# Half one's layer-one tail moved into steps five to seven, transfers spread over more batches, 39 expert blocks

## The chip, the cores and the metric

The kernel runs on one core of a Trainium2 chip. The metric is the device time of one execution in microseconds, the median of the runs.

## The reference, cut to what matters

Eight sequences of 256 tokens with 128 features go through one layer. Each is normalised, and then x + attention(xn) + ffn(xn) is written. The core of it:

```python
attn = softmax(causal(q @ k.T))                      # 16 heads of 64
adj  = clip(attn + eye, 0, 1); deg = adj.sum(-1)
for l in range(2):                                   # graph layers on the values
    h = (adj @ (feats @ gnn_w[l] + gnn_b[l])) / deg
    feats = gelu(h + feats)
out = layer_norm((attn @ v + feats @ lin_w + lin_b) @ Wo)
...
gates = sigmoid(xf @ Wg); vals, idx = top_k(gates, 2)   # 8 experts, 2048 tokens
routed = sum over the two experts of w * (silu(x @ We1) * (x @ We3)) @ We2
ffn = (shared + routed) / 3
```

## The kernel before, in words

The work is eight batches, one per sequence, each written out as a fixed order on every engine; semaphores tie the engines together. Each engine takes its instructions strictly in its own order. The batch kinds are first, second, mid (five of them) and last.

**Within a batch.** Sixteen heads go in eight pairs, a pair a step, in steps zero to seven. In step s TensorE transposes pair s-1 (`turn`, L1434), computes scores of pair s+1, values (`vh`), queries and keys of pair s+2, and layer one of pair s-1 (L1438). VectorE sets the diagonal of pair s (`set_diagonal`, L1003), masks pair s+1 and takes its maximum (`mask_scores`, `negmax` in L983) and splits queries and keys; ScalarE does exps, copies and tanhs. Behind the steps comes a tail per half (eight heads each): `norms` (L1011 to L1014), `scale_layer1` (L1020, L1022), gelu one (L797, with a table load ahead of it where exps came before), layer two (L1462, L1464), `weigh2` (L1470), `scale_weigh2` (L1177), `sum_layer2` (L1184), gelu two (L811), and then stacks and output products (L1477, L1367), split by `split_stack` (L995). `product_jobs` holds TensorE's order and the PSUM banks; ORDER and JOBS are made from it.

**GpSimd** in each batch finishes the sequence before (L612 to L618), adds biases to the values (`bias_v`, L666) and to gelu one's output (`bias_f1`, L674) and makes the value term of the output in three operations (`weigh_values`, L685, L687, L690), in the order bias_v(0), bias_v(1), bias_f1(0), weigh_values(0), bias_f1(1), weigh_values(1). `weigh_values` needs `norms_done`.

**Experts.** The first batch routes all 2048 tokens: `choose_best` in step seven, `choose_second` (L1074 to L1086) behind `scale_layer1(b, 1)`, then the rank product on TensorE (`rrank`, L1416) and `copy_ranks`. In the second batch VectorE counts blocks and fills slots, and GpSimd scatters the 16 token tiles to the expert blocks in DRAM, two indirect DMAs a tile (L623): 14 tiles ahead of bias_v(0), two at its end. The five mid batches carry eight of the 40 blocks of 128 tokens each: `bturn` (L1392), `bup` (L1396), `bdown` (L1401), each block one step behind the other; block n is turned in step n+1. SP loads a block's tokens and weights four ahead (`load_block`, L430 to L433) and stores its result. In the last batch GpSimd gathers all 16 tiles back (L630, 32 indirect DMAs) ahead of bias_v(0), and VectorE adds them to the seven earlier results (`combine`, L1166): four in steps four to seven, three at the end.

Of the kernel before, what the change touches and what calls it, by code (L numbers as in the profile page):

```python
# [48 lines left out]
BLOCKS = 40  # L49
MIDS = 5  # L50
PER_MID = BLOCKS // MIDS
BUFS = 4
KINDS = ("first", "second", "mid", "last")
It = namedtuple("It", "kind r")


def product_jobs(kind):

    jobs = []
    mid, first, more = kind == "mid", kind == "first", kind != "last"  # L60
    two = lambda what, n: [(what, 2 * n), (what, 2 * n + 1)]
    for s in range(PAIRS):
# [12 lines left out]
        if mid and s >= 1:  # L75
            jobs.append(("bturn", s - 1))
        if s == 0:
            jobs += [("gate_up", 0), ("up", 0)]
        if mid and s >= 2:
            jobs.append(("bup", s - 2))  # L80
# [4 lines left out]
        if mid and s >= 3:  # L85
            jobs.append(("bdown", s - 3))
# [5 lines left out]
    if mid:  # L92
        jobs += [("bturn", 7), ("bup", 6)]
    jobs += two("layer1", PAIRS - 1)
    if mid:
        jobs.append(("bdown", 5))
    jobs += two("layer2", 0)
    if mid:
        jobs.append(("bup", 7))
    jobs += two("weigh2", 0)  # L100
    if first:
        jobs.append(("rrank", 0))
    if mid:
        jobs.append(("bdown", 6))
    jobs += two("layer2", 1)
    if more:
        jobs.append(("x_turn", 0))
    if mid:
        jobs.append(("bdown", 7))
    jobs += two("weigh2", 1)  # L110
# [32 lines left out]
LINKS = {"first": 38, "second": 20, "mid": 8, "last": 15}  # L143

once_in = lambda kind, n: tuple(n if k == kind else 0 for k in KINDS)
COUNTS = {

    "qk": PAIRS, "vh": PAIRS, "scores": H, "turn": H, "layer1": H, "gate_up": 1, "up": 1,
    "down": 1, "layer2": 4, "weigh2": 4, "stack": PAIRS, "x_turn": 1, "out": PAIRS, "out_turn": (0, 1, 1, 1),
# [8 lines left out]
    "weigh2_scaled": 4, "layer2_sum": 2, "y_normed": (0, 1, 1, 1), "y_var": (0, 1, 1, 1), "xa_done": 1,  # L158
# [3 lines left out]
    "v_biased": 2, "values_out": 2, "f1_biased": 2, "y_rstd": (0, 1, 1, 1), "result_done": (0, 1, 1, 1),  # L162
    "pool_chain": (2, 3, 3, 3),

    "result_left": (0, 1, 1, 1),

    "bturn": once_in("mid", PER_MID), "bx_copied": once_in("mid", PER_MID), "bup": once_in("mid", PER_MID),
    "btanh_done": once_in("mid", PER_MID), "bsilu_made": once_in("mid", PER_MID),
    "bhid_made": once_in("mid", PER_MID), "bdown": once_in("mid", PER_MID), "by_copied": once_in("mid", PER_MID),

    "rturn": once_in("first", 4), "rgates": once_in("first", 2), "rrank": once_in("first", 1),
# [3 lines left out]
    "slots_set": once_in("second", 1), "rank_copied": once_in("first", 1),  # L175
# [6 lines left out]
def place_of(b):  # L182
    return {"first": 0, "second": 1, "last": MIDS + 2}.get(b.kind, 2 + (b.r or 0))

# [6 lines left out]
def made_until(name, b):  # L191

    first, second, mid, last = (per(name, k) for k in KINDS)
    if b.kind == "first":
        return 0
    if b.kind == "second":
        return first
    if b.kind == "mid":
        return first + second + b.r * mid
    return first + second + MIDS * mid + {"last": 0, "end": last}[b.kind]  # L200


def build(nc, x, gamma_in, Wq, Wk, Wv, gnn_w, gnn_b, lin_w, lin_b, Wo, gamma_out,
# [6 lines left out]
    with ExitStack() as ctx:  # L210
# [176 lines left out]
        def _(sp):  # L387
# [37 lines left out]
            def load_block(b, n):  # L425
                need(sp, b, "bdown", n - BUFS + 1)
                k = b.r * PER_MID + n
                e = sp.value_load(block_e[0:1, k:k + 1], min_val=0, max_val=EXPERTS - 1)
                u, landed = n % BUFS, once[f"blk{n % BUFS}"]
# [6 lines left out]
            def store_block(b, n):  # L436
                need(sp, b, "by_copied", n + 1)
                sp.dma_start(ys_rows[b.r * PER_MID + n], yb[:, n % BUFS]).then_inc(once[f"ys{n % BUFS}"], 16)
# [4 lines left out]
            sp.wait_ge(once["scattered"], 16 * 2 * TILES)  # L443
# [102 lines left out]
        def _(pool):  # L546
# [154 lines left out]
            for r in range(MIDS):  # L701
                batch(It("mid", r))
# [876 lines left out]
```

## Time and profile before

| | |
|---|---|
| runs shown | 686.58, 684.45, 686.45 us, median 686.45 |
| profiled execution | 688.92 us, its span 686.8 us |
| TensorE busy | 557.8 us (81%) |
| VectorE, ScalarE, GpSimd busy | 489.9, 435.9, 303.1 us |
| chain that ended last, by engine | PE 44%, DVE 22%, POOL 11%, ACT 11%, issue 10% |
| mean granted TensorE clock | 0.944 |

In the rows, PE is TensorE and PEld its weight loads, DVE VectorE, ACT ScalarE, POOL GpSimd, SP SyncE (SPq its queue). A granted clock of 1.00 is 2.4 GHz, 0.5 is 1.2 GHz. Idle time in square brackets stands ahead of the instruction, with what ended it. Busy times of TensorE are modelled at their ends.

### The profile page before, as it was taken

How to read it: one execution, taken by the hardware profiler on the slowest of the kernel's cores; microseconds unless marked ns; L12 is line 12 of the kernel's file. 1: busy time of each engine (PE TensorE's matmuls, PEld its weight loads, DVE VectorE, ACT ScalarE, POOL GpSimd, SP SyncE). 2: the span in 40 equal slices, each digit the busy share in tenths (PEclk: the TensorE clock that was granted, in tenths of full speed). 3: DMA queues.
4: the chain of work that ended last, by engine and by line, in shares of the span. 5: the costliest groups of instructions: out<-in, count | busy, mean ns of one | idle time of the engine just before them, and what ended most of it. 6: DMA issues, size and time to landing. Idle time of an engine off the chain costs nothing.

```text
span 686.8 us, 13935 instructions
## 1 busy us (share of the span) xinstructions
PE 557.8 (81%) x4591; PEld 501.4 (73%) x4591; DVE 489.9 (71%) x1521; ACT 435.9 (63%) x1250; POOL 303.1 (44%) x205
## 2 busy tenths in 40 slices
PE   4689569880889978999789987999789997996373
PEld 3578458770688977899688986899688986885262
DVE  4598997742777678766877679766877679646565
ACT  4578437781369855788459864687459875696141
POOL 4624741477932066111911057111821148277871
PEclk9899979996899999999999999999999999999697
DMA  8300000111031312113030312213040220043001
GB/s 238 143 9 1 1 0 2 43 51 32 0 94 46 94 34 86 44 41 96 9 112 16 89 41 69 59 40 93 9 116 9 74 63 12 14 108 80 17 1 31
DMA packets 48389, 36.37 MB, mean 53 GB/s; under 512 B 5952, under 2 KB 46016, under 8 KB 48064
## 3 DMA queue, kind: packets, MB, share of 16 engines
q1 hardware_dynamic: 45984, 30.77, 15.3%
q0 software_dynamic: 2048, 4.20, 2.2%
q8 instruction: 38, 0.62, 0.4%
q10 hardware_dynamic: 288, 0.52, 0.2%
q14 instruction: 31, 0.25, 0.1%
HBM read 26.17 MB, written 9.31 MB: 52 GB/s over the span
## 4 chain that ended last, share of the span: by engine, by line
PE 44%; DVE 22%; POOL 11%; ACT 11%; issue 10%; DMA 1%; POOLq 0%; SPq 0%; DVEq 0%
PE psum L1367 6%; POOL rows L630 5%; PE psum L1396 4%; PE psum L1369 4%; PE psum L1368 4%; POOL xs L623 4%; DVE h L1022 4%; PE psum L1434 3%; DVE h L1184 3%; PE psum L1477 3%; PE psum L1462 3%; PE psum L1505 2%; PE psum L1438 2%; ACT work L749 2%; PE psum L1439 2%
## 5 line engine op out<-in xcount | busy, mean ns | idle before, releaser
L749 ACT ACTIVATE work<-work,negmax 128x128 f32<-128x128 f32 (+1 forms) x256 | 114.6, 455 | 24.0 <-DVE negmax L983 23.9
L666 POOL TENSOR_TENSOR h<-vh,b_row 128x1024 f32<-128x1024 f32 x16 | 35.9, 2249 | 157.2 <-ACT vh L759 157.2
L1462 PE MATMUL psum<-et,f 128*64 128x256 f32 x256 | 52.0, 469 | 53.7 <-ACT f L797 53.7
L1003 DVE COPY_PREDICATED work<-ident,D 128x512 f32<-128x512 uint32 x64 | 47.1, 736 | 23.5 <-issue 23.5
L1462 PEld LDWEIGHTS psum<-et,f 128*64 128x64 f32 x256 | 22.2, 160 | 56.3 <-issue 56.3
L823 ACT CAST of_t_hi<-psum 128x512 fp32r<-128x512 f32 x64 | 37.4, 588 | 37.8 <-PE psum L1477 37.8
L995 DVE TENSOR_TENSOR of_t_lo<-psum,of_t_hi 128x512 fp32r<-128x512 f32 x64 | 43.8, 687 | 24.0 <-ACT of_t_hi L823 23.6
L1438 PE MATMUL psum<-vh,et 128*128 128x130 f32 x256 | 51.5, 283 | 8.6 <-ACT vh L759 5.6
L754 ACT COPY et<-psum 128x384 f32<-128x384 f32 x128 | 56.2, 502 | 2.0 <-PE psum L1434 2.0
L1434 PE MATMUL psum<-ident,work 128*128 128x128 f32 x384 | 52.5, 273 | 3.5 <-DVE work L1003 3.4
L1022 DVE TENSOR_TENSOR h<-l,h 128x1024 f32<-128x1024 f32 x16 | 36.4, 2276 | 25.7 <-POOL h L666 25.2
L612 POOL TENSOR_TENSOR rstd<-var_eps,minus_half 128x2 f32<-128x2 f32 x8 | 5.7, 712 | 110.1 <-DVE var_eps L924 110.1
L674 POOL TENSOR_TENSOR h<-f,b_row 128x1024 f32<-128x1024 f32 x16 | 39.6, 2478 | 32.3 <-ACT f L797 32.3
L980 DVE CUSTOM_DVE_ANT_0 work<-psum,mask 128x256 f32<-128x256 f32 x128 | 53.7, 419 | 0.0
L990 DVE TENSOR_TENSOR qk_lo<-psum,qk_hi 128x384 fp32r<-128x384 f32 x64 | 35.4, 553 | 25.5 <-ACT qk_hi L741 25.3
L797 ACT ACTIVATE f<-h 128x1024 f32<-128x1024 f32 x16 | 16.9, 1057 | 56.3 <-DVE h L1022 56.2
L1367 PE MATMUL psum<-of_t_hi,o_w_lo 128*128 128x256 f32 x128 | 41.4, 324 | 13.7 <-DVE of_t_lo L995 13.7
L749 ACT ACTIVATION_READ_ACCUMULATOR work<-work,negmax 128x1 f32 x256 | 50.7, 198 | 0.0
L1439 PE MATMUL psum<-vh,et 128*128 128x130 f32 x256 | 49.8, 276 | 0.0
L1440 PE MATMUL psum<-vh,et 128*128 128x130 f32 x256 | 49.7, 276 | 0.0
L816 ACT COPY work<-psum 128x512 f32<-128x512 f32 x32 | 18.8, 588 | 47.9 <-PE psum L1464 47.9
L1438 PEld LDWEIGHTS psum<-vh,et 128*128 128x128 f32 x256 | 39.1, 192 | 13.7 <-issue 9.7
(230 smaller groups left out, 1967.3 us busy)
## 6 DMA issues: line engine op xcount, KB each, us to landing
blk<-in_L_ffn_We SPq DMA_DIRECT2D x120, 128.0 KB, 2.2
xb<-xs SPq DMA_DIRECT2D x40, 64.0 KB, 1.8
ys_rows<-yb SPq DMA_DIRECT2D x40, 64.0 KB, 1.9
xs<-f SPq DMA_DIRECT2D x2, 1024.0 KB, 7.2
x_in<-in_L_attn_x SPq DMA_DIRECT2D x8, 128.0 KB, 2.2
res<-yx SPq DMA_DIRECT2D x7, 128.0 KB, 1.8
blk<-res SPq DMA_DIRECT2D x7, 128.0 KB
out<-blk SPq DMA_DIRECT2D x7, 128.0 KB
```

What stands on the lines that cost most here:

```text
L749: nc.scalar.activation(e, e, ACT.Exp, bias=negmax[:, h, t:t + 1], scale=1.0, accum_out=D[:, h, t:t + 1]).then_inc(sem["exp_done"], 1)
L754: nc.scalar.copy(et[:, h, :], src[:, 0:3 * P]).then_inc(sem["et_copied"], 1)
L980: V.tensor_tensor_reduce(ex[:, h % 4, 1:3, :].rearrange("p k j -> p (k j)"), src[:, P:3 * P], mask1[:], 1.0, MASKED, ALU.add, ALU.max, mx[ ...
L995: V.tensor_tensor(of_t[1][:, p % STACKS, :], bank("stack", p, b.kind), plain(of_t[0][:, p % STACKS, :]), ALU.subtract).then_inc(sem["stack ...
L1003: V.copy_predicated(ex[:, r:r + 2, 0:3:2, :], ident[:].bitcast(U32).unsqueeze(1).unsqueeze(1).to_broadcast([P, 2, 2, P]), bc(D[:, 2 * p:2 ...
L1022: V.tensor_tensor(h1[:, :, hs, :], weighed, h1[:, :, hs, :], ALU.add).then_inc(sem["layer1_sum"], 1)
L1367: pe.matmul(out, a_at(a[1]), b_at(b[0]), start=start, stop=False)
L1434: ins = pe.transpose(dst[:, k * P:(k + 1) * P], ex[:, i % 4, k, :], ident[:])
L1438: pe.matmul(dst[:, 0:VHW], et[:, i, 0:P], vh[:, 0, i, :], start=True, stop=True)
L1439: pe.matmul(dst[:, VHW:2 * VHW], et[:, i, P:2 * P], vh[:, 0, i, :], start=True, stop=False)
L1440: ins = pe.matmul(dst[:, VHW:2 * VHW], et[:, i, 2 * P:3 * P], vh[:, 1, i, :], start=False, stop=True)
L1462: pe.matmul(dst[rows, at:at + T * P], f1[:, 0, h, :], et[:, h, 0:2 * P], start=True, stop=False)
```

## The change

- Blocks: 39 in place of 40. The batch kinds become first, second, third, mid (four) and last; the third carries seven blocks, one step later than a mid batch (its first `bturn` is in step two).
- VectorE: `norms` is cut into `norm_layers` (the reciprocal of layer one's sums, now linked) and `norm_values` (the other three operations). Half one has both in step five and `scale_layer1` in step six; half two has `norm_values` behind `scale_layer1`. `choose_second` goes behind the last stack split of the first batch. `split_stack(b, 0)` goes ahead of `sum_layer2(b, 1)`.
- ScalarE: gelu one of half one goes into step seven, ahead of that step's block copies and of the copies of the last pairs.
- GpSimd: weigh_values(0) goes between bias_v(0) and bias_v(1), in all batches but the last. Scatters: 11 tiles ahead of bias_v(0) and three at the end of the second batch, two in the third behind `finish`. Gathers: 13 tiles ahead of bias_v(0) in the last batch, three at its end.
- TensorE: `rrank` goes from the first batch's tail into step zero of the second, and `copy_ranks` with it.
- The last batch's `combine`: 0 in step seven, 1 behind `sum_layer2(b, 0)`, 2 and 3 between the stack splits, the others at the end.
- SP: in the third batch the result is stored first, then SP waits for all scatters and loads four blocks.

```diff
-BLOCKS = 40
-MIDS = 5
-PER_MID = BLOCKS // MIDS
+BLOCKS = 39
+MIDS = 4
+PER_MID = 8
+IN_THIRD = BLOCKS - MIDS * PER_MID
+RUN = {"third": (IN_THIRD, 1), "mid": (PER_MID, 0)}
+def block_at(kind, stage, s):
+    many, lag = RUN.get(kind, (0, 0))
+    n = s - stage - lag
+    return [n] if 0 <= n < many else []
...
+    bturn = lambda s: [("bturn", n) for n in block_at(kind, 1, s)]
+        if s == 0 and second:
+            jobs.append(("rrank", 0))
...
-    if first:
-        jobs.append(("rrank", 0))
...
+            def run_blocks(b, first_loads):
+                many = RUN[b.kind][0]
+                if not first_loads:
+                    for n in range(BUFS):
+                        load_block(b, n)
+                leave_result(b, place_of(b) - 1, place_of(b) * 16)
+                if first_loads:
+                    sp.wait_ge(once["scattered"], 16 * 2 * TILES)
+                    for n in range(BUFS):
+                        load_block(b, n)
+                next_x(b, place_of(b) + 1)
...
-                    scatter(range(14))
+                    scatter(range(11))
+                if b.kind == "third":
+                    scatter(range(14, TILES))
...
-                    gather(0, "gathered_a")
-                    gather(TILES // 2, "gathered_b")
+                    gather(range(13), "gathered_a")
...
-                bias_v(0)
-                bias_v(1)
...
+                bias_v(0)
+                if b.kind != "last":
+                    weigh_values(0)
+                bias_v(1)
                 bias_f1(0)
-                weigh_values(0)
+                if b.kind == "last":
+                    weigh_values(0)
                 bias_f1(1)
                 weigh_values(1)
                 if b.kind == "second":
-                    scatter(range(14, TILES))
+                    scatter(range(11, 14))
+                if b.kind == "last":
+                    gather(range(13, TILES), "gathered_b")
...
+                    if s == 7:
+                        gelu1(b, 0)
...
-                gelu1(b, 0)
...
-            def norms(b, hf, link):
+            def norm_layers(b, hf, link):
...
-                V.reciprocal(rG[:, hs], l1[:, hs, :, 2 * DH])
+                link(V.reciprocal(rG[:, hs], l1[:, hs, :, 2 * DH]))
+
+            def norm_values(b, hf, link):
...
                 link(V.reciprocal(rD[:, hs], D[:, hs]))
...
-                    if s == 6:
-                        norms(b, 0, link)
+                    if s == 5:
+                        norm_layers(b, 0, link)
+                        norm_values(b, 0, link)
...
+                    if s == 6:
+                        scale_layer1(b, 0, link)
...
+                    if last and s == 7:
                         dve.wait_ge(once["res_loaded"], 16 * (B - 1))
-                        dve.wait_ge(once["gathered_a"], 16 * TILES)
-                    if last and s >= 4:
-                        combine(b, s - 4, link)
-
-                    if s == 7:
-                        scale_layer1(b, 0, link)
-                        if first:
-                            choose_best(b, link)
+                        dve.wait_ge(once["gathered_a"], 16 * 2 * 13)
+                        combine(b, 0, link)
+                    if first and s == 7:
+                        choose_best(b, link)
...
-                norms(b, 1, link)
+                norm_layers(b, 1, link)
                 scale_layer1(b, 1, link)
-                if first:
-                    choose_second(b, link)
+                norm_values(b, 1, link)
...
+                split_stack(b, 0)
                 sum_layer2(b, 1)
-                split_stack(b, 0)
...
                 for p in range(2, 8):
+                    if last and p in (3, 4):
+                        combine(b, p - 1, link)
                     split_stack(b, p)
+                if first:
+                    choose_second(b, link)
```

## Rows read from the trace of the kernel before

**Rows 1.** Windows of two mid batches: length, busy us (count) of each engine, PEclk, DMA.

```profile
280.20:358.20 78.00, 70.90 (x608) 64.96 (x607) 57.84 (x176) 54.91 (x162) 26.05 (x13) 0.98 0.20 59
...
514.60:590.50 75.90, 69.43 (x608) 63.85 (x605) 57.08 (x176) 54.98 (x161) 26.93 (x13) 1.00 0.12 36
```

**Rows 2.** The list of waits, whole span: total us, times, longest.

```profile
PE psum L1462 <- ACT f L797: 53.7, 15, 16.0
...
DVE h L1022 <- POOL h L666: 25.2, 2, 15.8
...
PE psum L1416 <- DVE rows L1080: 10.5, 1, 10.5
```

**Rows 3.** Windows inside one mid batch: its steps, and a stretch of its tail.

```profile
280.20:320.30 40.10, 39.52 (x336) 36.03 (x334) 27.18 (x129) 35.67 (x125) 4.38 (x4) 1.00 0.17 49
...
336.40:348.40 12.00, 10.07 (x81) 8.96 (x81) 10.43 (x12) 6.09 (x12) 10.08 (x5) 0.86 0.20 58
```

**Rows 4.** Timeline of VectorE in that batch: start us, us, what.

```profile
315.85 0.17 DVE L983 TENSOR_SCALAR negmax<-mx 128x4 f32<-128x4 f32 x1
...
316.32 0.18 DVE L1013 TENSOR_TENSOR mx<-l,negmax 128x16 f32<-128x16 f32 x1
316.54 0.17 DVE L1014 TENSOR_SCALAR mx<-mx 128x16 f32<-128x16 f32 x1
...
327.82 1.50 DVE L1013 TENSOR_TENSOR mx<-l,negmax 128x16 f32<-128x16 f32 x1
329.36 1.84 DVE L1014 TENSOR_SCALAR mx<-mx 128x16 f32<-128x16 f32 x1
331.11 1.21 DVE L1020 TENSOR_TENSOR l<-l,rG 128x1024 f32<-128x1024 f32 x1
332.36 2.82 DVE L1022 TENSOR_TENSOR h<-l,h 128x1024 f32<-128x1024 f32 x1
...
344.56 3.08 DVE L1184 TENSOR_TENSOR h<-h,f 128x1024 f32<-128x1024 f32 x1
```

**Rows 5.** Timeline of GpSimd in that batch.

```profile
329.24 1.92 POOL L685 TENSOR_TENSOR vh<-vh,mx 128x1024 f32<-128x1024 f32 x1
...
344.35 2.21 POOL L690 TENSOR_TENSOR l<-l,vh 128x1024 f32<-128x1024 f32 x1
```

**Rows 6.** Timeline of ScalarE in that batch.

```profile
324.50 1.28 ACT L797 ACT_TABLE_LOAD   x1
...
330.96 0.38 ACT L782 ACTIVATE bhid<-psum 128x256 f32<-128x256 f32 x1 [0.50 <-PE psum L1396]
335.21 1.06 ACT L797 ACTIVATE f<-h 128x1024 f32<-128x1024 f32 x1 [3.87 <-DVE h L1022]
```

**Rows 7.** Timeline of TensorE in that batch.

```profile
336.41 0.66 PE L1462 MATMUL psum<-et,f 128*64 128x256 f32 x4 [3.26 <-ACT f L797]
```

**Rows 8.** Timeline of VectorE in the first batch.

```profile
64.87 1.43 DVE L983 TENSOR_SCALAR negmax<-mx 128x4 f32<-128x4 f32 x1
...
87.12 0.29 DVE L1078 TENSOR_REDUCE rows<-rows 128x16 f32<-128x128 f32 x1
87.44 2.12 DVE L1079 TENSOR_TENSOR rows<-rows 128x128 f32<-128x128 f32 x1
```

**Rows 9.** Timeline of GpSimd: the last scatter, and the end of `finish` in mid 0.

```profile
194.93 0.96 POOL L623 DMA_INDIRECT xs<-rows,slots  x1 [0.30 <-issue]
...
208.25 0.74 POOL L618 TENSOR_TENSOR yx<-yx,ffn 128x256 f32<-128x256 f32 x1
```

**Rows 10.** Groups of instructions by line, 115 to 680 us: busy us, mean ns, idle before.

```profile
L1396 PE MATMUL psum<-xb_t,blk 128*128 128x128 f32 x320 | 43.0, 277 | 0.0
```

**Rows 11.** Timeline of SP's queue: the last load of the first block.

```profile
199.52 0.38 SPq L433 DMA_DIRECT2D blk<-in_L_ffn_We  x1
```

**Rows 12.** The page's DMA issues: count, KB each, median us to landing.

```profile
blk<-in_L_ffn_We SPq DMA_DIRECT2D x120, 128.0 KB, 2.2
```

**Rows 13.** Timeline of TensorE in step two of mid 0.

```profile
213.79 0.27 PE L1392 MATMUL psum<-ident,xb 128*128 128x128 f32 x1
```

**Rows 14.** One line's instructions (L1166): ns min/median/max, first and last start us.

```profile
L1166 DVE SCALAR_TENSOR_TENSOR blk<-rows,weight,blk x28: 339/347/419, 619.6 to 676.7; 128x128 f32<-128x128 f32 x28
```

More of the change, by code:

```diff
@@ L140 @@
 }
-LINKS = {"first": 38, "second": 20, "mid": 8, "last": 15}
+LINKS = {"first": 40, "second": 22, "third": 10, "mid": 10, "last": 17}
 once_in = lambda kind, n: tuple(n if k == kind else 0 for k in KINDS)
+in_blocks = (0, 0, IN_THIRD, PER_MID, 0)
 COUNTS = {
     "qk": PAIRS, "vh": PAIRS, "scores": H, "turn": H, "layer1": H, "gate_up": 1, "up": 1,
-    "down": 1, "layer2": 4, "weigh2": 4, "stack": PAIRS, "x_turn": 1, "out": PAIRS, "out_turn": (0, 1, 1, 1),
+    "down": 1, "layer2": 4, "weigh2": 4, "stack": PAIRS, "x_turn": 1, "out": PAIRS, "out_turn": (0, 1, 1, 1, 1),
     "vh_copied": PAIRS,
@@ L174 @@
     "a_shift": once_in("first", 1), "ranked": once_in("first", 1),
[L175 removed]
+    "slots_set": once_in("second", 1), "rank_copied": once_in("second", 1),
     "combined": once_in("last", 7),
@@ L182, in place_of, with block_of @@
 def place_of(b):
-    return {"first": 0, "second": 1, "last": MIDS + 2}.get(b.kind, 2 + (b.r or 0))
+    return {"first": 0, "second": 1, "third": 2, "last": MIDS + 3}.get(b.kind, 3 + (b.r or 0))
+def block_of(b, n):
+    return n if b.kind == "third" else IN_THIRD + b.r * PER_MID + n
 def per(name, kind):
@@ L191, in made_until @@
 def made_until(name, b):
[L193 to L197, printed above, removed]
+    first, second, third, mid, last = (per(name, k) for k in KINDS)
     if b.kind == "mid":
-        return first + second + b.r * mid
-    return first + second + MIDS * mid + {"last": 0, "end": last}[b.kind]
+        return first + second + third + b.r * mid
+    return {"first": 0, "second": first, "third": first + second,
+            "last": first + second + third + MIDS * mid,
+            "end": first + second + third + MIDS * mid + last}[b.kind]
 def build(nc, x, gamma_in, Wq, Wk, Wv, gnn_w, gnn_b, lin_w, lin_b, Wo, gamma_out,
@@ L625, in scatter, with gather @@
                             in_=xnr[:, n], in_offset=None).then_inc(once["scattered"], 16)
-            def gather(first_tile, landed):
-                for n in range(first_tile, first_tile + TILES // 2):
+            def gather(some, landed):
+                for n in some:
                     for k in range(2):
@@ L829, in batch @@
             def batch(b):
-                mid, first, more = b.kind == "mid", b.kind == "first", b.kind != "last"
+                first, more = b.kind == "first", b.kind != "last"
+                bx = lambda s: [copy_bx(b, n) for n in block_at(b.kind, 1, s)]
+                btanh = lambda s: [block_tanh(b, n) for n in block_at(b.kind, 2, s)]
                 need(act, b, "norms_done", 0)
@@ L896, in _ @@
             batch(It("second", None))
+            batch(It("third", None))
             for r in range(MIDS):
@@ L1213, in batch @@
             def batch(b):
-                mid, first, last, more = b.kind == "mid", b.kind == "first", b.kind == "last", b.kind != "last"
+                first, last, more = b.kind == "first", b.kind == "last", b.kind != "last"
+                second = b.kind == "second"
+                bhidden = lambda s: [block_hidden(b, n) for n in block_at(b.kind, 2, s)]
+                by = lambda s: [copy_by(b, n) for n in block_at(b.kind, 4, s)]
                 link = linker(b)
-                second = b.kind == "second"
                 mask_scores(b, 0)
@@ L1306, in _ @@
             batch(It("second", None))
+            batch(It("third", None))
             for r in range(MIDS):
@@ L1552, in _ @@
             batch(It("second", None))
+            batch(It("third", None))
             for r in range(MIDS):
```

161 lines of the change are left out of this document (71 added, 90 removed).

## The prediction

> **What bounds the kernel now.** I read the windows by batch first. A batch with expert blocks lasts 78.0 us, and the one without a clock dip 75.9 [rows 1]. Then the waits: TensorE idles 53.7 us ahead of the second layer's products (L1462) until ScalarE's gelu, 10.5 us ahead of the rank product (L1416) until the router's arithmetic, and VectorE idles 25.2 us, in two waits, until GpSimd has biased the values (L666) [rows 2]. Then one middle batch (280.2 to 358.2) in two windows: in steps zero to seven TensorE is busy 39.52 of 40.10 us, so nothing off TensorE can shorten them; from 336.4 it is busy 10.07 of 12.00 at a granted 0.86 [rows 3]. The gain lies in the tail behind the steps.
>
> The tail's chain reads off four timelines. `norms(b, 1)` and `scale_layer1(b, 1)` on VectorE hold a 16-element product of 1.50 us and a 16-element affine of 1.84, where the same forms beside an idle GpSimd take under 0.2, and a sum that takes 2.82 [rows 4]. Each ends with a GpSimd operation: the affine starts at 329.36 and ends at 331.20, L685 runs from 329.24 to 331.16 [rows 4, 5]. So these VectorE forms and GpSimd's tensor operations exclude each other, and the waiting one goes next. Gelu one of half two therefore starts at 335.21, 3.87 us after ScalarE was free [rows 6], layer two starts at 336.41 after 3.26 us of idle TensorE [rows 7], and that stretch then runs partly at the lower clock of 1.2 GHz (0.86 is the mean with 2.4) [rows 3].
>
> **A middle batch after the change** (times on the trace of before). Half one's norms follow the last mask but one, a step (40.1 us by seven, 5.7 [rows 3]) ahead of the `negmax` at 315.85: 310.2 to 311.0. GpSimd's three value operations follow at 1.92, 1.9 and 2.21 [rows 5], so 311.0 to 317.2. Cost one: the last pair's `negmax`, due at 315.85 [rows 4], is a form that waited 1.43 us for a GpSimd operation in the first batch [rows 8]; it waits until 317.2, and the exps, transposes and copies behind it on ScalarE slip 1.3. Cost two: the table load and gelu one of half one, 1.28 + 1.06 [rows 6], now stand ahead of the last pair's transposed copies instead of behind them; layer one of the last pair slips 1.5. Against that, layer two no longer waits for that gelu. I put its start 0.2 later than before (from -0.6, if `negmax` slips free, to +1.5). VectorE's `scale_layer1(b, 0)`, moved to step six, puts the last diagonal off by 3.9 us; its transposes come a step later, so that is covered, with no reserve left.
>
> Gain: `norms(b, 1)` shrinks to one reciprocal, and the value work of half one is off GpSimd. A reciprocal, the product of 1.21 and a sum of the same size make 2.7 us, over by 330.1. Late next is ScalarE's own queue: the tanh of block 7, started at 330.96 before [rows 6], ends at 331.5. Gelu one then starts at 331.5 against 335.21 (-3.7). Layer two is then bound by TensorE's weigh2 and a block: 333.2 against 336.41 (-3.2). Without the idle stretch I expect no dip, which is worth 75.9 against 78.0 in whole batches and 1.7 us in this stretch (-4.9). Then one collision stays: the last `sum_layer2` took 3.08 us [rows 4] and still meets L690, which I place at 340.05 to 342.25; it ends at 343.4 against 347.64 (-4.2). Splitting stack 0 ahead of it takes out its place in the queue for the rest: **-4.6** per middle batch that dipped, three times, and -2.5 for the last one, which showed no dip [rows 1]. Bounds -2.5 (the dip comes anyway) and -7 (no collisions). Sum -16.3.
>
> **First batch.** `choose_second` leaves TensorE's way: 10.5 us of wait go [rows 2]. But GpSimd starts the value norms right behind `bias_v(0)`, some 8 us of work until `bias_v(1)` is done, and VectorE's `negmax`, both scalings and `attn_shift` go turn by turn with it; I place the last diagonal 8 us later and gelu one of half two only 1 us earlier. Layer two of half two then starts some 7 us earlier, bound by its own gelu, and the collision of the last sum with L690 leaves **-5** (bounds 0 and -10.5).
>
> **Second batch.** `choose_second`, twelve operations of 0.29 [rows 8] with their links (before, four of them waited for GpSimd, one to 2.12), now stands ahead of the first mask: +3.2. The rank product and its copy add 0.4. Three tiles fewer are six scatters at a pitch of 0.96 + 0.30 = 1.26 [rows 9], -7.6 on `bias_v(0)`. VectorE now waits for that in step six, ahead of the last diagonal, so transposes and layer one follow it, and `bias_v(1)` comes behind three value operations; 6.6 are left. Net **-3.0** (bounds -7.6 and +2).
>
> **Third batch.** One block fewer: L1396 alone is 43.0 / 40 = 1.1 us a block [rows 10], with its turn and down product about 1.4. The tail gives 4.6. But four scatters now stand behind `finish` (L618), which ends at 208.99 [rows 9]; the fourth ends at 214.2. Before, the last scatter ended at 195.89, the first block's last load was issued at 199.52 and landed about 2.2 later [rows 9, 11, 12]: 5.8 behind the scatter, now 220.0. TensorE reaches step two's `bturn` at 213.79 [rows 13], and everything behind it waits in its order: +6.2. The one step of lag covers part of the delay, not all. Net **+0.2** (bounds -6 and +3).
>
> **Last batch.** Six gathers fewer ahead of `bias_v(0)`, -7.5; but the last diagonal now waits behind it, and `combine(1)` stands ahead of `scale_weigh2`, beside GpSimd's value work. `combine` is four operations of 0.347 on two SBUF tiles [rows 14], seen only beside indirect DMAs: 1.4 at least; if it goes turn by turn like L1079, at 2.12 [rows 8], 8. I take 7, nearest to the forms with two SBUF inputs that waited. Two more combines between the stack splits cost 1.7 beyond VectorE's slack. Net **+1** (bounds -6 and +5).
>
> The Trainium skill ("SBUF — State Buffer", Who interferes with whom) says that a VectorE instruction with two SBUF inputs contends with a GpSimd instruction that reads SBUF, and that the one issued second fully blocks. The trace agrees for L1013 (1.50 us); no run here shows it for `combine`. By that rule the last batch is +1, without it about -4.
>
> **Sum.** -16.3 - 5.0 - 3.0 + 0.2 + 1.0 = -23.1. The profiled execution took 688.92 (span 686.8), so 665.8; the three runs shown have a median of 686.45, 2.5 lower, so 663.4.
>
> **Rivals.** *The turns cost less than I think*: value operations fall into gaps and the third batch's loads are there in time. For it: VectorE waits in steps two to five of a middle batch anyway. Against: `negmax` was caught in the one place where GpSimd ran beside it. Middle batches -7 each (-10 more) and the third without its stall (-6): 647. *Slower*: in step six `negmax`, the scaling and its sum each wait out a GpSimd operation, 1.43 + 1.9 + 2.2 = 5.5, and the gelu with its table load (2.34) pushes the last pair's copies: 7.8 on a TensorE that had no reserve there. It decides once the steps lose more than the 4.6 that the tail returns; at 3.2 over, seven batches give 709. Against: the last diagonal has 3.9 us of slack. *Nothing moves*: the tail is bound by the copies and splits behind weigh2, what gelu gains is given back at `sum_layer2`, and the stall eats the first batch's gain: 686.
>
> **How the numbers follow.** Forecast 0.70, turns cheaper 0.20, slower 0.07, nothing 0.03. A change within 0.3% (2 us) can't be told from none. Faster is forecast and cheap turns, 0.90; same 0.03; slower 0.07. The range goes from the cheap-turns case with the first batch at its bound as well (-5.5 more), 642, to the forecast with the dips of four batches kept (4 x 2.1) and the last batch at +5: 676.
>
> **What would show it.** Right: layer two's wait for gelu under 15 us in all; the dips of the middle batches gone, each near 73.5; one wait of some 6 us for block loads in the third batch; no wait ahead of the rank product; `negmax` near 1.4 us once a batch. Wrong: middle batches still at 78, or the last diagonal ending a TensorE wait in every middle batch.

## The result and the profile after

The changed kernel takes 669.33 us, the median of four runs (667.94 to 671.42); the kernel before, run beside it, takes 686.52. The ratio is 0.9748, with a 95% interval of 0.9719 to 0.9776. The forecast was 663.4 with a range of 642 to 676: the sign and the range hold, and the forecast gain of 23.1 us came to 17.2 in the medians and 20.9 between the two profiled spans (686.8 and 665.9).

The windows by batch of the kernel after, which answer to [rows 1] (length, busy us and count of each engine, PEclk, DMA): the first, second and third batch, a middle one, the last.

```profile
27.00:104.57 77.57, 68.22 (x544) 60.67 (x540) 68.44 (x236) 51.66 (x149) 35.50 (x19) 0.94 0.01 3
104.57:191.69 87.12, 63.29 (x508) 55.89 (x509) 54.54 (x189) 50.82 (x145) 54.33 (x41) 0.90 0.08 25
191.69:273.57 81.88, 70.32 (x595) 64.11 (x592) 54.46 (x173) 54.42 (x158) 29.70 (x17) 0.96 0.26 75
348.27:422.97 74.70, 69.90 (x608) 63.83 (x605) 55.40 (x176) 54.44 (x161) 25.39 (x13) 1.00 0.21 61
572.39:654.21 81.82, 60.15 (x472) 53.49 (x468) 59.16 (x159) 47.96 (x136) 57.06 (x45) 0.90 0.17 46
```

A batch is counted from one copy of y (L907) to the next. All four middle batches now take 74.7 at a granted clock of 1.00. Against the batches of before, in us:

| | first | second | third | middle, each | last | sum |
|---|---|---|---|---|---|---|
| before | 85.3 | 89.4 | 78.5 | 77.9, 78.3, 78.1, 75.9 | 84.6 | |
| after | 77.6 | 87.1 | 81.9 | 74.7 | 81.8 | |
| measured | -7.7 | -2.3 | +3.4 | -11.4 in all | -2.8 | -20.8 |
| forecast | -5.0 | -3.0 | +0.2 | -16.3 in all | +1.0 | -23.1 |

The list of waits of the kernel after (total us, times, longest) answers to [rows 2].

```profile
PE psum L1459 <- DVE work L1019: 24.3, 3, 13.8
DVE h L1042 <- POOL h L676: 21.4, 2, 10.7
...
PE psum L1426 <- DVE yb L1169: 8.9, 5, 1.8
...
PE psum L1415 <- DMA blk<-in_L_ffn_We: 6.7, 1, 6.7
PE psum L1530 <- DVE mx L996: 6.3, 8, 3.6
...
PE psum L1487 <- ACT f L813: 4.5, 2, 2.6
```

Layer two's wait for gelu fell from 53.7 us to 4.5, and the wait ahead of the rank product is gone. TensorE now waits for the last diagonal instead: 24.3 us at the transposes of the last pair (L1459; the longest, 13.8, in the second batch, another in the last), and 8.9 in five waits at a block's down product (L1426), which are the third and the four middle batches. The 3.6 us ahead of scores (L1530) stand in the second batch, behind `choose_second`. What ends those five is seen in the timelines of VectorE, then GpSimd and TensorE, in a middle batch; they answer to [rows 4, 5, 7].

```profile
381.41 2.16 DVE L1019 COPY_PREDICATED work<-ident,D 128x512 f32<-128x512 uint32 x1
...
384.90 0.72 DVE L999 TENSOR_SCALAR negmax<-mx 128x4 f32<-128x4 f32 x1
...
389.16 1.23 DVE L1042 TENSOR_TENSOR h<-l,h 128x1024 f32<-128x1024 f32 x1
390.31 2.70 DVE L1019 COPY_PREDICATED work<-ident,D 128x512 f32<-128x512 uint32 x1
...
410.84 2.35 DVE L1205 TENSOR_TENSOR h<-h,f 128x1024 f32<-128x1024 f32 x1
```

```profile
381.06 1.92 POOL L695 TENSOR_TENSOR l<-l,negmax 128x1024 f32<-128x1024 f32 x1
383.06 2.54 POOL L698 TENSOR_TENSOR l<-l,vh 128x1024 f32<-128x1024 f32 x1
...
389.81 2.61 POOL L676 TENSOR_TENSOR h<-vh,b_row 128x1024 f32<-128x1024 f32 x1 [4.21 <-ACT vh L775]
```

```profile
393.23 0.71 PE L1426 MATMUL psum<-blk,bhid 128*128 128x128 f32 x4 [1.78 <-DVE yb L1169]
```

The diagonal of pair six starts inside L695, which ends at 382.98, and takes 2.16 us; that of pair seven starts inside `bias_v`, which ends at 392.42, and takes 2.70. Each ends 0.6 behind the GpSimd operation. The copy of a block's result (L1169), queued behind it on VectorE, is what the down product waits for. `negmax` of the last pair takes 0.72 and not the 1.4 that the prediction gave as a sign of being right: the stretch of pair six's diagonal brings it to the end of L698 (383.06 to 385.60).

### The profile page after: what moved, and what is told of

Same layout as the page of the kernel before. It is cut to its first block, busy times and chain, and to the rows that moved or that the text cites. A ratio compares the mean times of both kernels' runs of the same rounds, so it can differ in the third digit from the quotient of the medians.

```text
span 665.9 us, 13886 instructions
## 1 busy us (share of the span) xinstructions
PE 555.8 (83%) x4578; PEld 499.7 (75%) x4578; DVE 479.0 (72%) x1518; ACT 434.0 (65%) x1248; POOL 298.6 (45%) x205
## 4 chain that ended last, share of the span: by engine, by line
PE 47%; DVE 22%; issue 11%; POOL 9%; ACT 7%; DMA 1%; SPq 1%; POOLq 0%; DVEq 0%; ACTq 0%
PE psum L1389 5%; PE psum L1420 4%; PE psum L1487 4%; POOL rows L639 4%; POOL xs L632 4%; PE psum L1391 3%; PE psum L1390 3%; PE psum L1495 3%; PE psum L1459 3%; PE psum L1502 3%; ACT work L765 3%; PE psum L1463 3%; DVE h L1205 2%; PE psum L1426 2%; PE psum L1465 2%
## 5 line engine op out<-in xcount | busy, mean ns | idle before, releaser
L1019 DVE COPY_PREDICATED work<-ident,D 128x512 f32<-128x512 uint32 x64 | 66.0, 1032 | 29.2 <-issue 29.0
L1459 PE MATMUL psum<-ident,work 128*128 128x128 f32 x384 | 54.3, 279 | 24.3 <-DVE work L1019 24.3
L676 POOL TENSOR_TENSOR h<-vh,b_row 128x1024 f32<-128x1024 f32 x16 | 37.4, 2342 | 79.6 <-ACT vh L775 79.5
L1459 PEld LDWEIGHTS psum<-ident,work 128*128 128x128 f32 x384 | 45.6, 145 | 26.2 <-issue 24.9
L1463 PE MATMUL psum<-vh,et 128*128 128x130 f32 x256 | 53.7, 292 | 12.2 <-ACT vh L775 10.0
L770 ACT COPY et<-psum 128x384 f32<-128x384 f32 x128 | 56.2, 500 | 10.1 <-PE psum L1459 10.0
L693 POOL TENSOR_TENSOR vh<-vh,mx 128x1024 f32<-128x1024 f32 x16 | 39.6, 2474 | 50.9 <-DVE mx L1034 50.9
L1011 DVE TENSOR_TENSOR of_t_lo<-psum,of_t_hi 128x512 fp32r<-128x512 f32 x64 | 43.4, 688 | 23.7 <-ACT of_t_hi L839 23.1
L1463 PEld LDWEIGHTS psum<-vh,et 128*128 128x128 f32 x256 | 40.6, 198 | 17.8 <-issue 14.9
L996 DVE CUSTOM_DVE_ANT_0 work<-psum,mask 128x256 f32<-128x256 f32 x128 | 53.7, 419 | 0.0
L1464 PE MATMUL psum<-vh,et 128*128 128x130 f32 x256 | 51.4, 284 | 0.0
L1465 PE MATMUL psum<-vh,et 128*128 128x130 f32 x256 | 51.3, 283 | 0.0
L775 ACT COPY vh<-psum 128x512 f32<-128x512 f32 x64 | 37.9, 593 | 18.3 <-PE psum L1391 18.3
L782 ACT COPY l<-psum 128x260 f32<-128x260 f32 x128 | 42.3, 379 | 9.0 <-PE psum L1465 9.0
L1487 PE MATMUL psum<-et,f 128*64 128x256 f32 x256 | 43.1, 399 | 4.5 <-ACT f L813 4.5
```

The costliest lines, as they stand in the source:

```text
L770: nc.scalar.copy(et[:, h, :], src[:, 0:3 * P]).then_inc(sem["et_copied"], 1)
L782: nc.scalar.copy(l1[:, h, :, :], src[:, 0:T * VHW].rearrange("p (t d) -> p t d", t=T)).then_inc(sem["layer1_copied"], 1)
L996: V.tensor_tensor_reduce(ex[:, h % 4, 1:3, :].rearrange("p k j -> p (k j)"), src[:, P:3 * P], mask1[:], 1.0, MASKED, ALU.add, ALU.max, mx[ ...
L1011: V.tensor_tensor(of_t[1][:, p % STACKS, :], bank("stack", p, b.kind), plain(of_t[0][:, p % STACKS, :]), ALU.subtract).then_inc(sem["stack ...
L1019: V.copy_predicated(ex[:, r:r + 2, 0:3:2, :], ident[:].bitcast(U32).unsqueeze(1).unsqueeze(1).to_broadcast([P, 2, 2, P]), bc(D[:, 2 * p:2 ...
L1459: ins = pe.transpose(dst[:, k * P:(k + 1) * P], ex[:, i % 4, k, :], ident[:])
```

## The experiments

All but one start from the changed kernel, whose ratio is 0.9748; the last three also carry edits of earlier ones. Batch lengths are read as above. The labels stand for their edits.

**diag_free.** GpSimd's second bias waits until the last diagonal is written.

```diff
                     need(pool, b, "vh_copied", 4 * hf + 4)
+                    if hf == 1 and b.kind in ("third", "mid"):
+                        need(pool, b, "diag_set", PAIRS)
```

> GpSimd's bias_v(1) waits for the last diagonal in the third and the four middle batches. Theory (the last diagonal is stretched by GpSimd's tensor operation beside it, and TensorE's wait of 1.78 us at L1426 in each of these batches is the price): the diagonal of pair seven falls from 2.70 to about 0.74 us, the mean of all diagonals from 1032 to below 850 ns, a middle batch from 74.7 to about 73.0, and the time from 669.3 to 661 to 663. Rival one (layer two's start is bound by ScalarE's copies of layer one anyway): the wait at L1426 goes and the middle batch stays at 74.7, 669. Rival two (bias_v(1), later, now holds up gelu one of half two): middle batches over 75.5, 672 or more.

Measured: 661.39 us, ratio 0.9657 (0.9628 to 0.9687), and a middle batch of 72.9, each of the four. VectorE's timeline of this kernel, the last two diagonals of a middle batch:

```profile
379.73 2.16 DVE L1021 COPY_PREDICATED work<-ident,D 128x512 f32<-128x512 uint32 x1
...
388.62 0.73 DVE L1021 COPY_PREDICATED work<-ident,D 128x512 f32<-128x512 uint32 x1
```

The last diagonal takes 0.73, TensorE's waits at the down product are gone, and the batch gains 1.8 us, the size of the wait. Both rivals fall. The mean of all diagonals is 877 ns, not under 850: pair six still meets L695.

**loads_early.** The last tiles are all scattered at the end of the second batch, and the third loads its first four blocks ahead of storing the result.

```diff
-                    scatter(range(14, TILES))
+                    pass
...
-                    scatter(range(11, 14))
+                    scatter(range(11, TILES))
...
-                if not first_loads:
-                    for n in range(BUFS):
-                        load_block(b, n)
-                leave_result(b, place_of(b) - 1, place_of(b) * 16)
                 if first_loads:
                     sp.wait_ge(once["scattered"], 16 * 2 * TILES)
-                    for n in range(BUFS):
-                        load_block(b, n)
+                for n in range(BUFS):
+                    load_block(b, n)
+                leave_result(b, place_of(b) - 1, place_of(b) * 16)
```

> All five last tiles are scattered at the end of the second batch, and SP loads the third batch's first four blocks ahead of storing the result. Theory (the third batch loses 6.7 us to the late loads and about 2 more to the lower clock that follows): the wait at L1415 falls below 0.5, the third batch goes from 81.9 to 74 to 75.5, the time to 661 to 663. Rival (four more scatters, 5.0 us at a pitch of 1.26, are exposed on GpSimd ahead of finish): the third batch keeps over 79, the time is 666 to 669.

Measured: 663.13 us, ratio 0.9687 (0.9661 to 0.9713). First TensorE's timeline of the changed kernel where it waits, then that kernel by windows in the same stretch, then the third batch of loads_early by windows:

```profile
210.55 0.45 PE L1415 MATMUL psum<-ident,xb 128*128 128x128 f32 x1 [6.68 <-DMA blk<-in_L_ffn_We]
```

```profile
207.20:214.00 6.80, 3.45 (x16) 3.48 (x17) 0.72 (x2) 1.87 (x7) 0.00 (x0) 0.50 0.66 184
```

```profile
193.03:266.77 73.74, 68.66 (x595) 62.33 (x592) 55.96 (x173) 53.96 (x159) 27.34 (x15) 1.00 0.29 83
```

The third batch goes from 81.9 to 73.7, and no wait for block loads is left. That is 8.2 us: the wait of 6.7, and 1.5 that are left for products at 1.2 GHz behind the idle stretch (3.45 us of busy TensorE at the granted 0.50 of the window, which would be some 1.7 less at 1.00). The four added scatters cost the second batch nothing that can be told (87.9 against 87.1).

**choose_back.** `choose_second` alone returns to the first batch's tail.

```diff
                 norm_values(b, 1, link)
+                if first:
+                    choose_second(b, link)
...
-                if first:
-                    choose_second(b, link)
                 if last:
```

> choose_second alone goes back into the first batch's tail, behind the second half's norms; the rank product stays in the second. Theory (the first batch's gain comes from this move; twelve operations of 0.29 us with links, some turn by turn with GpSimd): the first batch 77.6 plus 4 to 8, the second 87.1 less 3 (the 3.64 us that TensorE waits for the maximum at L1530), so plus 1 to 5 net, 670 to 674. Rival (the move only shifts a wait from one batch to the next; the first batch's gain is the overlap of half one's value work): first plus 3, second less 3 or more, 668 to 670.

Measured: 672.44 us, ratio 0.9817 (0.979 to 0.9844). The first batch takes 87.2 against 77.6, the second 83.6 against 87.1: net +6.1 in the profiled executions, +3.1 in the medians. VectorE's timeline of choose_back shows why the first batch loses more than I expected; the twelve operations, 3.2 us at the batch's end, take 10.1 here:

```profile
86.13 2.33 DVE L1097 TENSOR_TENSOR rows<-rows,rank 128x128 f32<-128x128 f32 x1
...
88.82 1.57 DVE L1099 TENSOR_TENSOR rows<-rows 128x128 f32<-128x128 f32 x1
90.42 1.99 DVE L1100 TENSOR_TENSOR rows<-rows 128x128 f32<-128x128 f32 x1
92.33 2.15 DVE L1102 TENSOR_TENSOR rows<-rows 128x16 f32<-128x16 f32 x1
```

So this move is the whole of the first batch's gain: without it the batch is slower than before (85.3). It gives 3.5 back in the second. (Kernels that share the changed first batch spread from 77.6 to 79.0.)

**combine_late.** `combine(1)` of the last batch goes between the stack splits.

```diff
                 sum_layer2(b, 0)
-                if last:
-                    combine(b, 1, link)
...
-                    if last and p in (3, 4):
+                    if last and p in (2, 3, 4):
```

> In the last batch combine(1) goes from behind the first layer-two sum to between the stack splits. Theory (it stands in VectorE's queue ahead of the scalings of half two while GpSimd's value work blocks it, 6.50 us against 1.25 alone): each combine takes 1.25, the last batch goes from 81.8 to 77 to 78, the time to 664.5 to 665.5. Rival (the same GpSimd operations then hold the scaling and the sum of half two, and gelu two is due no earlier): the last batch 81 or more, 668.5 to 669.5.

Measured: 667.69 us, ratio 0.9758 (0.9728 to 0.9788), no difference that can be told. VectorE's timeline of the changed kernel has the price of the place:

```profile
634.59 6.50 DVE L1187 SCALAR_TENSOR_TENSOR blk<-rows,weight,blk 128x128 f32<-128x128 f32 x4
...
646.22 1.25 DVE L1187 SCALAR_TENSOR_TENSOR blk<-rows,weight,blk 128x128 f32<-128x128 f32 x4
```

Moved, it takes 1.25, but the last batch falls only from 81.8 to 79.9. The last sum of layer two now starts inside GpSimd's last value add and takes 3.07 where it took 1.21, and TensorE's wait of 4.80 ahead of the output products becomes three that make 3.1. These products run partly at the lower clock in both kernels. Of 5.3 us of blocked VectorE, 1.9 had been on the path: the expectation was too high, and the rival nearer.

**gelu_back.** Gelu one of half one alone returns to the tail.

```diff
-                    if s == 7:
-                        gelu1(b, 0)
                     bx(s)
...
                 btanh(8)
+                gelu1(b, 0)
                 copy_l1(b, H - 2)
```

> Gelu one of half one alone goes back behind the last pair's block copies. Theory (its table load of 1.28 and itself of 1.06 us stand there ahead of the last pair's copies of layer one, as the prediction had it): layer two starts up to 2.3 us later, a middle batch goes from 74.7 to 76 to 77, the time from 669 to 676 to 686. Rival (the last diagonal held those copies up anyway, so ScalarE has the 2.3 us to spare): 74.7 and 668 to 670.

Measured: 685.12 us, ratio 0.9989 (0.9962 to 1.0015): the whole gain is gone with this one move. Two of its middle batches by windows, then the timelines of ScalarE, TensorE and VectorE at the start of a tail:

```profile
358.46:434.78 76.32, 69.97 (x608) 63.91 (x605) 56.66 (x176) 54.61 (x161) 24.98 (x13) 1.00 0.21 60
434.78:512.65 77.87, 71.51 (x608) 65.33 (x605) 56.67 (x176) 54.61 (x161) 24.99 (x13) 0.98 0.21 59
```

```profile
482.54 1.28 ACT L813 ACT_TABLE_LOAD   x1
483.83 1.06 ACT L813 ACTIVATE f<-h 128x1024 f32<-128x1024 f32 x1
```

```profile
485.03 0.66 PE L1486 MATMUL psum<-et,f 128*64 128x256 f32 x4 [1.15 <-ACT f L813]
```

```profile
485.75 2.66 DVE L1039 TENSOR_TENSOR l<-l,rG 128x1024 f32<-128x1024 f32 x1
```

The table load and the gelu stand ahead of the last copies of layer one, so layer two waits 1.15 and half two's scaling starts late, where it meets `bias_f1(0)` and takes 2.66. The batch loses 1.6 without a dip (76.3 against 74.7): 1.15 for that wait, and 0.45 more ahead of the output products (1.74 against 1.29). Three of four also dip, which costs another 1.6 with the same instructions. The first, second, third and last batch lose 1.7 to 2.7 each as well.

**weigh_back** and **norms_back** undo the value work's moves one at a time.

```diff
-                if b.kind != "last":
-                    weigh_values(0)
                 bias_v(1)
                 bias_f1(0)
-                if b.kind == "last":
-                    weigh_values(0)
+                weigh_values(0)
```

> GpSimd alone gets its old order back: half one's value work behind bias_f1(0), in all batches. The norms of half one stay in step five, those of half two behind the scaling. Theory of the prediction (with the value work of half one in the tail, half two's scaling, sum and layer-two sums meet it): a middle batch 74.7 plus 1.5 to 3, the time 678 to 690. Rival (what the tail loses, the last diagonals, now beside nothing but bias_v, give back; 1.8 us a batch): a middle batch 73.5 to 75, the time 660 to 670.

```diff
+                norm_values(b, 1, link)
                 scale_layer1(b, 1, link)
-                norm_values(b, 1, link)
```

> Half two's norm_values alone goes back ahead of its scaling. Theory (GpSimd is idle there now, so the three forms take 0.25, 0.18 and 0.17 us and a link each, 0.9 in all): a middle batch 74.7 plus 0.6 to 0.9, the time 669 plus 4 to 7. Rival one (they pull GpSimd's value work of half two forward into the scaling, as before): plus 2 to 3.3 a batch, 685 to 695. Rival two (gelu one of half two waits for something later): 668 to 670.

Measured: 673.0 us and 0.9793 (0.9748 to 0.9837) for the first, 670.82 and 0.9766 (0.9724 to 0.9807) for the second; middle batches of 74.8 (one of four dipped, 76.2) and 74.7. Neither is told from the changed kernel; the first lies between its two theories, the second is nearest its rival two. **value_old** undoes both together.

> The changed kernel with both moves of the value work undone together, each of which cost under 4 us when undone alone: GpSimd's value work of half one behind bias_f1(0), and half two's norm_values ahead of its scaling. Theory of the prediction (the two cover one another: only together do they bring back the product of 1.50 and the affine of 1.84 ahead of half two's scaling): a middle batch 74.7 plus 1.5 to 3.3, the time 680 to 692. Rival (gelu one's move is the gain, and the diagonals, free again, return what the norms take): a middle batch 74.7 to 75.5, 669 to 675.

Measured: 676.32 us, ratio 0.9854 (0.981 to 0.9897). Middle batches take 75.2, and 76.8 in the two that dipped, so in a middle batch the pair is worth 0.5 us and some steadiness against dips. In the medians it is worth 7.0 us, told from the changed kernel; the first and third batch lose as well (80.9 and 83.9 against 77.6 and 81.9). This lies between what the two theories said.

**gelu_alone** starts from the kernel before and moves two operations that belong together, half one's scaling and the gelu that reads its sum, in the middle batches only.

```diff
+                    if mid and s == 7:
+                        gelu1(b, 0)
                     if mid and s >= 1:
                         copy_bx(b, s - 1)
...
-                gelu1(b, 0)
+                if not mid:
+                    gelu1(b, 0)
...
-                    if s == 7:
+                    if s == (6 if mid else 7):
                         scale_layer1(b, 0, link)
```

> The kernel before with one part of the change alone, in the five middle batches: scale_layer1 of half one in step six and gelu one of half one in step seven. Blocks, transfers, norms and GpSimd's order stay as before. Theory (this move is what the middle batches gain by: without it they took 76.3, or 77.9 with a dip): a middle batch 74.5 to 75.5 without a dip against 75.9 or 78.0, the time 684.5 to 686.5 less 10 to 15, 670 to 676. Rival (the norms' forms of 1.50 and 1.84 beside the value work still hold gelu one of half two, as the prediction had it): a middle batch 77 to 78, 682 to 687.

Measured: 666.55 us, ratio 0.9717 (0.9678 to 0.9756), as fast as the whole change and below the 670 to 676 expected. A middle batch of it by windows:

```profile
420.68:494.30 73.62, 69.41 (x608) 63.80 (x605) 55.53 (x176) 54.66 (x160) 25.79 (x13) 1.00 0.22 62
```

All five middle batches take 73.6 to 73.7, none dips, and each beats the changed kernel's by 1.1. What the gelu sets free shows on GpSimd, whose `bias_f1(0)` waited 4.42 us for it in the kernel before (first line) and stands right behind `bias_v(1)` in gelu_alone; then gelu_alone's GpSimd, VectorE and TensorE, to be set beside [rows 4, 5, 7]:

```profile
326.92 2.37 POOL L674 TENSOR_TENSOR h<-f,b_row 128x1024 f32<-128x1024 f32 x1 [4.42 <-ACT f L797]
```

```profile
463.21 2.81 POOL L674 TENSOR_TENSOR h<-f,b_row 128x1024 f32<-128x1024 f32 x1
465.99 1.91 POOL L685 TENSOR_TENSOR vh<-vh,mx 128x1024 f32<-128x1024 f32 x1
```

```profile
468.62 1.19 DVE L1016 TENSOR_TENSOR mx<-l,negmax 128x16 f32<-128x16 f32 x1
...
469.93 3.22 DVE L1023 TENSOR_TENSOR l<-l,rG 128x1024 f32<-128x1024 f32 x1
473.18 1.22 DVE L1025 TENSOR_TENSOR h<-l,h 128x1024 f32<-128x1024 f32 x1
```

```profile
475.64 0.66 PE L1465 MATMUL psum<-et,f 128*64 128x256 f32 x4 [1.29 <-ACT f L797]
```

Half one's value work starts 45.3 us into the batch in place of 49.0. Half two's norm product, affine, scaling and sum still meet part of it, but take 5.8 in place of 7.4, and TensorE waits 1.29 for half two's gelu in place of 3.26.

In a tail it runs beside value_old to within 0.02 us until half two's last sum. Here are that sum and GpSimd's last value add in gelu_alone, then the same in value_old with the stack split that now stands ahead:

```profile
482.12 1.64 DVE L1187 TENSOR_TENSOR h<-h,f 128x1024 f32<-128x1024 f32 x1
...
482.75 3.08 POOL L690 TENSOR_TENSOR l<-l,vh 128x1024 f32<-128x1024 f32 x1
```

```profile
341.42 0.69 DVE L1008 TENSOR_TENSOR of_t_lo<-psum,of_t_hi 128x512 fp32r<-128x512 f32 x1 [0.31 <-ACT of_t_hi L836]
342.02 3.06 DVE L1202 TENSOR_TENSOR h<-h,f 128x1024 f32<-128x1024 f32 x1
...
341.78 2.23 POOL L698 TENSOR_TENSOR l<-l,vh 128x1024 f32<-128x1024 f32 x1
```

In the first the sum is ahead and GpSimd waits; in the second the split lets GpSimd ahead and the sum waits. It ends 63.1 us into the batch against 65.4, and the batches differ by 1.6 (73.6 and 75.2).

**all_three** joins diag_free, loads_early and combine_late.

> The free last diagonal, the early loads and the late combine together. If they add up (they stand in different batches but the third's diagonal): 74.7 to 72.9 in middle batches, the third from 81.9 to 72, the last from 81.8 to 79.9, so 669 less 7.2, less 9.9, less 1.9: 649 to 652. Rival (the third batch loses one of its two gains, since its diagonal or its loads cover the other): 653 to 656.

Measured: 650.36 us, ratio 0.9481 (0.9439 to 0.9523). The third batch takes 71.9, the middle ones 72.9, the last 79.9: they add up.

**scale_late**, on top of it, leaves the second and the last batch in their old order, since there `bias_v(0)` is late.

```diff
-                    if s == 6:
+                    if s == (7 if second or last else 6):
                         scale_layer1(b, 0, link)
...
-                    if s == 7:
+                    if s == 7 and b.kind not in ("second", "last"):
                         gelu1(b, 0)
...
                 btanh(8)
+                if b.kind in ("second", "last"):
+                    gelu1(b, 0)
...
-                if b.kind != "last":
+                if b.kind not in ("second", "last"):
                     weigh_values(0)
```

> On top of all three (650.4): in the second and the last batch, where bias_v(0) stands behind scatters and gathers, scale_layer1 of half one goes back behind the last diagonal, gelu one of half one back into the tail and GpSimd's value work behind bias_f1(0). Theory (TensorE's waits of 13.8 and 10.3 us for the last diagonal go, and layer two then waits for bias_v(0) and its gelu alone): the second batch from 87.2 to 80 to 83, the last from 79.9 to 76 to 78, the time 641 to 646. Rival (gelu one and its table load, in the tail, take the place of the wait): each within 2 us of what it was, 648 to 652.

Measured: 647.72 us, ratio 0.9449 (0.9409 to 0.949). By the profile TensorE's wait for diagonals falls from 24.1 us to 1.1, and its wait for gelu one rises from 4.5 to 18.9. The second batch goes to 83.5 and the last to 78.4, -3.7 and -1.4: of the 23 us of waits removed 5.1 were gained, less than the theory had expected, since the gelu behind `bias_v(0)` is late as well. The medians do not tell the two kernels apart.

**sum_first**, on top of that, puts the last sum ahead of the split again and lets GpSimd's last value add wait for it.

```diff
-                split_stack(b, 0)
                 sum_layer2(b, 1)
+                split_stack(b, 0)
...
                     need(pool, b, "pool_chain", hf + 1 + chained)
+                    if hf == 1:
+                        need(pool, b, "layer2_sum", 2)
```

> On top of the kernel with the late scaling (647.7): the sum of half two's layer two goes ahead of the first stack split again, as in the kernel before, and GpSimd's last value add waits for that sum, so that neither waits out the other. Theory (in a middle batch the split ahead puts the sum 0.9 us into GpSimd's last add, 2.35 us in place of 1.22, and gelu two of half two is late by as much; the two kernels that differ in this order part at just that sum, by 1.6 us a batch): the sum takes 1.2 to 1.3, a middle batch goes from 72.9 to 71.8 to 72.4, the time to 639 to 645. Rival (the value add, later, holds up the stacks of half two instead): a middle batch 72.7 to 73.5, 647 to 651.

Measured: 637.11 us, ratio 0.9282 (0.9244 to 0.932), the fastest of all and below what was expected. VectorE's timeline of it, half two's last sum in a middle batch, then that batch by windows:

```profile
389.57 1.23 DVE L1208 TENSOR_TENSOR h<-h,f 128x1024 f32<-128x1024 f32 x1
```

```profile
329.72:401.33 71.61, 69.85 (x608) 63.89 (x605) 52.28 (x176) 54.14 (x160) 24.51 (x13) 1.00 0.22 64
```

The sum takes 1.23 instead of 2.35, and each middle batch 71.6, with TensorE busy 69.9 of it. Of the 8.2 us between the profiled spans of the two kernels (642.8 and 634.6) the four middle batches make 5.1.

## Why the prediction was right, and where it was not

The direction and the range came true, but that the sum of the batches lies only 2.3 us from the forecast (-20.8 against -23.1) is in part luck: the second, third and middle batches came out 8.8 worse than forecast, the first and the last 6.5 better.

The events of a middle batch, in us from its start, set the forecast beside the kernels (the forecast's times less 280.24, the batch's start):

| | last diagonal | layer two starts | gelu one of half two | last sum ends | batch |
|---|---|---|---|---|---|
| before, first middle batch | 38.15 to 38.89 | 46.75 | 54.97 | 67.40 | 77.9 |
| forecast | off by 3.9 | 46.95 | 51.26 | 63.16 | near 73.5 |
| after | 42.03 to 44.74 | 49.05 | 53.32 | 64.92 | 74.7 |
| diag_free | 42.02 to 42.75 | 47.24 | 51.52 | 63.12 | 72.9 |
| gelu_alone | 40.47 to 43.18 | 47.49 | 53.78 | 63.10 | 73.6 |
| sum_first | 42.03 to 42.75 | 47.24 | 51.51 | 61.09 | 71.6 |

**The step that failed** is in the middle batch: "`scale_layer1(b, 0)`, moved to step six, puts the last diagonal off by 3.9 us; ... so that is covered, with no reserve left." It was put off by 3.88. But with no reserve left any stretch had to come out at the end, and there was one that I had not priced: at its new time the diagonal meets `bias_v(1)` and takes 2.70 in place of 0.73. Layer two started 2.3 us later, not 0.2. In diag_free, with that stretch alone taken out, the tail meets the forecast to within 0.3 us at three events, and the batch takes 72.9. The text had named this as the sign of being wrong; at 1.8 us a batch, four batches make 7.2, more than the 4.9 between -16.3 and -11.4.

**A term with the wrong sign.** "Splitting stack 0 ahead of it takes out its place in the queue for the rest" was written as part of the gain. The split lets GpSimd's last value add go first: 1.6 us a batch between gelu_alone and value_old. In the changed kernel itself the scaling ends 0.03 us behind the value add's start, so there the order alone may not have been enough; sum_first changed both, the order and a wait, and gained 1.3.

**Right in size, for another reason.** The forecast gave the gain to the norms and the value work, and took the moved gelu as "cost two", 1.5. The runs give it to the gelu: undone alone it costs everything (gelu_back), and done with its scaling alone it gives as much as the whole change (gelu_alone). The scaling is not the gain by itself, since gelu_back still has it in step six. The value moves cost nothing that can be told when undone one at a time, and 7.0 us together. What I had as a remark, that layer two no longer waits for that gelu, is a part of the term: 1.15 us go ahead of half one's layer two, but in gelu_alone 1.67 come back at a down product, behind the stretched diagonal, so that layer two starts no earlier than before (47.49 against 46.75). The larger part lies behind it: `bias_f1(0)` no longer waits for the gelu, GpSimd's value work starts 3.7 us earlier, and half two's scaling is done 1.2 us sooner. So the collision that the forecast wanted away did shrink, but by the gelu's move.

The dips went as forecast, in all four, and more than half of the middle batches' gain is theirs. Against the one batch that did not dip before (75.9), a batch gained 1.2 where the forecast had 2.5; these make 4.7 of the 11.4, the three dips the rest.

**First batch**, -7.7 against -5: `choose_second` is worth 9.6 there by choose_back (8.2 against the slowest of the kernels that share the first batch), near the upper bound of 10.5; the other moves take back some 2 at most, and no run tells which. **Second**: the 3.2 for `choose_second` measured 3.5. The net of -2.3 is not resolved: gelu_alone, whose second batch has the code of before, took 87.1 too.

**Third**, +3.4 against +0.2: the stall was 6.68 for 6.2 (four scatters at the pitch of 1.26 from 208.99 end at 214.0 and not 214.2, so the sum should have had 6.0). The terms that I left out are the lower clock behind it, 1.5, and the last diagonal, 1.7, as in the middle batches (diag_free: 80.2).

**Last**, -2.8 against +1: `combine(1)` was blocked for 6.50, as priced (7), but only 1.9 of it was on the path. A VectorE delay beside GpSimd work that the next sum waits for anyway is not to be added in full.

The Trainium skill ("SBUF — State Buffer", Who interferes with whom) lets a VectorE instruction with two SBUF inputs contend with GpSimd's reads, the second issued being blocked. The trace agrees for `combine` (1.25 beside indirect DMAs, 6.50 beside tensor operations) and for the diagonal, which reads `ident` and `D` from SBUF (0.73, and 2.70 beside). I had applied it to the first and not to the second.

None of the rivals came. The slower case was right in its place, steps six and seven, and too small there: 1.8 us, where by its own condition it had to lose more than the 4.6 of the tail. What stays open is why a batch with the same instructions dips or not (76.3 and 77.9 in gelu_back); the runs show only that it is rarer where the tail waits less.

## What to carry to other kernels

Where two engines exclude each other, moving an operation earlier prices every operation of either engine that it pushes into the other's time; list them by new start times, and give none of them the duration of its old place. Before crediting a bundle of moves, do each alone and undo each alone: here a gelu and its scaling, moved out of the tail, gave the middle batches all that they gained, and two other parts hid losses. A short wait that lets the critical one of two excluding operations go first gained 1.8 us a batch in diag_free and, with a change of order, 1.3 in sum_first; moving the value work away gained 0.5 (value_old).

## What the runs showed of the hardware

The predicated copy is among the VectorE forms that GpSimd's tensor operations hold up (0.73 us alone, 2.70 beside one), though its two inputs are a constant and a small broadcast tile. The waiting engine does not always go next: in the second batch of the changed kernel the sum below was issued inside the first of two value products and ended only after the second, issued after it (VectorE's and GpSimd's timelines).

```profile
155.29 4.71 DVE L1042 TENSOR_TENSOR h<-l,h 128x1024 f32<-128x1024 f32 x1 [10.71 <-POOL h L676]
```

```profile
155.12 1.92 POOL L693 TENSOR_TENSOR vh<-vh,mx 128x1024 f32<-128x1024 f32 x1
156.99 1.92 POOL L695 TENSOR_TENSOR l<-l,negmax 128x1024 f32<-128x1024 f32 x1
158.99 3.05 POOL L698 TENSOR_TENSOR l<-l,vh 128x1024 f32<-128x1024 f32 x1
```

From 155.29 to 160.00 are 4.71 us for a sum of 1.22; the third operation then waited for it, 3.05 against 1.9 to 2.2. The forecast let the waiting one always go next.
